# First attention of an audio tower: stationary values, scores with queries on partitions, softmax factor on GpSimd, new order of stages

### What does this kernel compute?

```python
def _L0_attn_ref(x, w_qkv, w_gates, w_out):
    ...
    qkv = jnp.einsum('bnf,fe->bne', x, w_qkv).reshape(b, n, 3, HEADS, DIM_HEAD)
    ...
    q = q * scale
    sim = jnp.einsum('bhid,bhjd->bhij', q, k)
    sim = SOFTCAP * jnp.tanh(sim / SOFTCAP)
    ...
    attn = jax.nn.softmax(sim, axis=-1)
    out = jnp.einsum('bhij,bhjd->bhid', attn, v)
    gates = jax.nn.sigmoid(jnp.einsum('bnf,fh->bhn', x, w_gates))[..., None]
    out = out * gates
    out = jnp.transpose(out, (0, 2, 1, 3)).reshape(b, n, HEADS * DIM_HEAD)
    return jnp.einsum('bne,ef->bnf', out, w_out)
```

```python
h = h + _L0_ffn_ref(_layernorm(h, axis=-1), ...)
h = h + _L1_attn_ref(_layernorm(h, axis=-1), ...)
h = h + _L1_ffn_ref(_layernorm(h, axis=-1), ...)
```

### What does the change do?

The scores exchange stationary and moving operand, so that queries lie on partitions. The denominator is now a reduction on VectorE over `probs` (new stage den); `fac` is (tanh + 1) over the denominator, and the half of the gate goes into the copy of the values (`scale=0.5`). GpSimd multiplies `probs` by `fac` (new stage nrm), VectorE transposes the result in 32x32 blocks to `probsT` (new stage pT), and in mix the values (32x64) are stationary and `probsT` (32 columns) moves. The result comes out with the head's dimensions on partitions, which is the layout that `out` needs: the stages oT on TensorE go, and ScalarE copies PSUM to `oT` directly (same name, 2 instructions as before). Mix has two parts instead of three (blocks 0, 1 and blocks 2, 3; each x32 program matmuls), and part 1 waits for part 0. Its results lie in banks 2 and 3 for both tiles, so the mix of a tile waits until the other's copies are done. The first halves get three banks (0, 1, 4), and the last pass has (2, 3) and, when the first halves are over, (2, 3, 4, 0). All lists in `ORDER` are new.

```diff
+FIRST, EARLY, EARLY_AFTER, LATE, LATE_AFTER = (0, 1, 4), (5, 6, 7), (5, 6, 7), (2, 3), (2, 3, 4, 0)
+ATT = ((2, 3), (2, 3))
+FILLER = 1
...
-        ln4_0.1 ln4_1.1 ln2_0.2 ln2_1.2 ln2_0.3 ln3_0.2 ln3_0.3 ln2_1.3 ln3_1.2 ln3_1.3 ones.3 ln4_0.2 ln4_0.3
...
+        nrm0.2 ln3_1.1 tok1.3 tokln1.3 tokln0.3 nrm1.2 ln4_1.1 ln4_0.1 ln2_0.2 nrm0.3 nrm1.3 ln2_1.2 ln2_0.3
...
+            def norm(j):
+                def stage(i):
+                    pool.wait_ge(f_ready[j], i + 1)
+                    p = probs[:, j].rearrange("p e c q -> p (e c) q")
+                    f = fac[:, :, :].rearrange("p e c -> p (e c)").unsqueeze(2).broadcast_to([P, H0, 32])
+                    nc.gpsimd.tensor_tensor(p, p, f, ALU.mult).then_inc(p_normed[j], 1)
+                return stage
...
-                        act.wait_ge(mix_done[j], 3 * (i - 1) + g + 1)
+                        act.wait_ge(mix_done[j], 2 * i)
                     b = ring1.ready(act, i, f"v{j}{g}")
-                    last = copy(v_aug[:, j, 6 * g:6 * g + heads, 0:DH0],
-                                b[:, 0:heads * DH0].rearrange("p (h d) -> p h d", d=DH0))
+                    last = nc.scalar.activation(v_s[:, j, 6 * g:6 * g + heads, :],
+                                                b[:, 0:heads * DH0].rearrange("p (h d) -> p h d", d=DH0), ACT.Copy,
+                                                scale=0.5)
...
-                    b = ring1.ready(act, i, f"oT{j}{g}")
-                    copy(oT[:, 4 * g:4 * g + 4, :],
-                         b.rearrange("p (k t) -> p k t", t=P)).then_inc(ring1.emptied(i, f"oT{j}{g}"), 1)
+                    act.wait_ge(mix_done[j], 2 * (i + 1))
+                    copy(oT[:, :, :].rearrange("p c (k b q) -> p b k c q", b=2, q=32)[:, g],
+                         att(j, g).rearrange("p (k c q) -> p k c q", k=2, q=32)).then_inc(o_copied[j], 1)
...
+            def den(j):
+                def stage(i):
+                    dve.wait_ge(exp_done, 2 * i + j + 1)
+                    st.done(nc.vector.tensor_reduce(rden[:, :, :], probs[:, j], AX.X, ALU.add), "den", j, i)
+                return stage
+
+            def fac_(j):
+                def stage(i):
+                    st.after("den", j, i)
                     ring1.read_out(dve, i, f"v{j}2")
...
+                    st.done(nc.vector.reciprocal(rden[:, :, :], rden[:, :, :]), "rden", j, i)
+                    st.after("rden", j, i)
+                    if i + j:
+                        dve.wait_ge(p_normed[1 - j], i + j)
+                    nc.vector.scalar_tensor_tensor(
+                        out=fac[:, :, :], in0=gate_t[:, j, :].rearrange("p (c e) -> p e c", e=2), scalar=1.0,
+                        in1=rden[:, :, :], op0=ALU.add, op1=ALU.mult).then_inc(f_ready[j], 1)
+                return stage
+
+            def probs_turned(j):
+                def stage(i):
+                    dve.wait_ge(p_normed[j], i + 1)
+                    if i:
+                        dve.wait_ge(mix_done[j], 2 * i)
+                    nc.vector.transpose(probsT[:, j].rearrange("p e c q -> p (e c q)"),
+                                        probs[:, j].rearrange("p e c q -> p (e c q)")).then_inc(p_turned[j], 1)
                 return stage
...
-                                      qkT[rows_, H0 // 2 + c, t], qkT[rows_, c, t], True, True)
+                                      qkT[rows_, c, t], qkT[rows_, H0 // 2 + c, t], True, True)
...
-                    for hd in range(6 * part, min(6 * part + 6, H0)):
-                        at = hd % 6 * (DH0 + 1)
-                        for g in range(4):
-                            q = slice(32 * g, 32 * g + 32)
-                            last = mm(att[q, hd // 6, at:at + DH0 + 1], probs[q, j, hd % 2, hd // 2, :],
-                                      v_aug[q, j, hd, :], True, True)
+                    if part == 0:
+                        pe.wait_ge(p_turned[j], i + 1)
+                        ring1.read_out(pe, i, *[f"v{j}{g}" for g in range(3)])
+                        if 2 * i + j:
+                            pe.wait_ge(o_copied[1 - j], 2 * (i if j == 0 else i + 1))
+                    else:
+                        pe.wait_ge(mix_done[j], 2 * i + 1)
+                    for hd in range(H0):
+                        e, c = hd % 2, hd // 2
+                        at = part * PAIR + 32 * c
+                        for b in range(2):
+                            q = slice(32 * (2 * part + b), 32 * (2 * part + b + 1))
+                            last = mm(att(j, b)[DH0 * e:DH0 * (e + 1), at:at + 32], v_s[q, j, hd, :],
+                                      probsT[q, j, e, c, :], True, True)
                     last.then_inc(mix_done[j], 1)
-                return stage
-
-            def oT_(j, g):
-                def stage(i):
-                    pe.wait_ge(o_ready, 2 * i + j + 1)
-                    b = ring1.claim(pe, i, f"oT{j}{g}")
-                    for k in range(4):
-                        c = 4 * g + k
-                        last = nc.tensor.transpose(b[:, k * P:(k + 1) * P], o_sb[:, c * P:(c + 1) * P], ident)
-                    last.then_inc(ring1.filled(i, f"oT{j}{g}"), 1)
                 return stage
```

More of the change, by code:

```diff
@@ L154, with __init__ @@
 class Ring:
-    def __init__(self, psum, banks, full, free, uses):
+    def __init__(self, psum, full, free, uses):
         self.psum, self.full_sem, self.free_sem, self.at = psum, full, free, {}
-        per = {}
-        for n, use in enumerate(uses):
-            b = banks[n % len(banks)]
-            self.at[use] = (b, per.get(b, 0))
-            per[b] = per.get(b, 0) + 1
+        held = [0] * len(full)
+        turn = list(range(len(full)))
+        for use, banks in uses:
+            b = min(banks, key=turn.index)
+            self.at[use] = (b, held[b])
+            held[b] += 1
+            turn.remove(b)
+            turn.append(b)
     def bank(self, i, use):
@@ L404, in split_name, with bank_uses @@
             return s, int(i or 0)
-        def uses(table, wanted):
-            return [(u, i) for s, i in map(split_name, ORDER["pe"]) if s in table and wanted(s, i) for u in table[s]]
-        ring1 = Ring(psum, (0, 1), full, free, uses(first_uses, lambda s, i: True))
-        early = Ring(psum, (5, 6, 7), full, free, uses({**prep_uses, **second_uses},
-                                                       lambda s, i: s in prep_uses or not which(i)))
-        late = Ring(psum, (2, 3, 4), full, free, uses(second_uses, lambda s, i: which(i)))
+        def bank_uses():
+            wanted, left = [], sum(split_name(token)[0] in first_uses for token in ORDER["pe"])
+            for s, i in map(split_name, ORDER["pe"]):
+                if s in first_uses:
+                    wanted += [((u, i), FIRST) for u in first_uses[s]]
+                    left -= 1
+                elif s in second_uses:
+                    wanted += [((u, i), (LATE if left else LATE_AFTER) if which(i) else EARLY if left else EARLY_AFTER)
+                               for u in second_uses[s]]
+                elif s in prep_uses:
+                    wanted += [((u, i), EARLY) for u in prep_uses[s]]
+            return wanted
+        ring1 = early = late = Ring(psum, full, free, bank_uses())
         prep = early
@@ L1566, in _ @@
                     ("xT", xT), ("tok", tok), ("out", out_))},
[L1567 to L1568 removed]
+                **{f"{s}{j}{h}": f(j, h) for j in range(2) for h in range(2) for s, f in (("s", scores),)},
+                **{f"mix{j}{h}": mix(j, h) for j in range(2) for h in range(2)},
                 "aT": aT, **{f"qk{m}": qk(m) for m in range(8)},
```

214 lines of the change are left out of this document (89 added, 125 removed).

### What did one profiled run look like?

One profiled execution on the slowest core, in us unless ns is written; L12 is line 12 of the kernel. 1 busy time (PEld: TensorE's weight loads), 2 busy tenths in 40 slices (PEclk: granted clock), 3 DMA queues, 4 the chain that ended last, 5 costly groups with the idle time before them and its releaser, 6 DMA issues.

```text
span 315.2 us, 11765 instructions
## 1 busy us (share of the span) xinstructions
PE 297.1 (94%) x5142; PEld 266.4 (85%) x5142; DVE 226.3 (72%) x481; ACT 128.0 (41%) x270; POOL 26.1 (8%) x49
## 2 busy tenths in 40 slices
PE   5589999899999999999999999999999999799797
PEld 4468998899888898999998899998988888688685
DVE  4769878796939585688757635736884778899992
ACT  2653556355543432344432433344232244243331
POOL 1021030000111200100003000000011200010000
PEclk9889999999999999999999999999999999999999
DMA  7997002200002000000000000000000100000001
GB/s 246 377 321 257 1 3 69 71 2 2 2 4 69 5 2 2 2 3 0 19 19 5 4 4 2 2 2 4 3 3 0 35 4 4 4 3 0 2 17 50
DMA packets 8821, 12.80 MB, mean 41 GB/s; under 512 B 826, under 2 KB 5698, under 8 KB 8772
## 3 DMA queue, kind: packets, MB, share of 16 engines
q1 hardware_dynamic: 8772, 12.06, 11.6%
HBM read 11.01 MB, written 1.05 MB: 38 GB/s over the span
## 4 chain that ended last, share of the span: by engine, by line
PE 88%; DVE 6%; issue 2%; DMA 1%; ACT 1%; POOL 0%; SPq 0%; ACTq 0%; DVEq 0%
PE psum L1230 79%; PE psum L1420 2%; PE psum L1442 2%; PE psum L1546 2%; DMA tokw_raw<-in_L_tok_W_dram 1%; PE psum L1326 1%; PE psum L1301 1%; PE psum L1523 1%; DVE xT_lo L867 1%; PE psum L1257 1%; DVE hha L862 1%; DVE qs L858 1%; DVE ln_st L913 1%; PE psum L1349 0%; DVE hha L854 0%
## 5 line engine op out<-in xcount | busy, mean ns | idle before, releaser
L556 POOL TENSOR_TENSOR ln_rs<-ln_mv,minus_half 128x1 f32<-128x1 f32 x40 | 24.5, 615 | 256.5 <-DVE ln_mv L916 256.5
L1230 PE MATMUL psum<-aT_hi,wqkv_hi 128*128 128x256 f32 x128 | 37.6, 293 | 0.0
L1230 PE MATMUL psum<-aT_lo,wqkv_hi 128*128 128x256 f32 x128 | 36.1, 282 | 0.0
L1230 PE MATMUL psum<-aT_hi,wqkv_lo 128*128 128x256 f32 x128 | 35.9, 280 | 0.0
L571 ACT ACTIVATE qkT<-psum 128x512 f32<-128x512 f32 x32 | 18.9, 595 | 31.6 <-PE psum L1230 31.5
L1230 PE MATMUL psum<-wout_s,oT 128*128 128x256 f32 x128 | 29.2, 381 | 0.0
L1230 PEld LDWEIGHTS psum<-wout_s,oT 128*128 128x128 f32 x128 | 23.7, 190 | 3.2
L1230 PEld LDWEIGHTS psum<-aT_hi,wqkv_hi 128*128 128x128 f32 x128 | 24.1, 188 | 0.9 <-issue 0.4
L1230 PEld LDWEIGHTS psum<-aT_lo,wqkv_hi 128*128 128x128 f32 x128 | 24.1, 188 | 0.1
L1230 PEld LDWEIGHTS psum<-aT_hi,wqkv_lo 128*128 128x128 f32 x128 | 24.1, 188 | 0.0
L1230 PE MATMUL psum<-bias_parts,pick_r 128*128 128x256 f32 (+1 forms) x40 | 16.2, 406 | 5.2 <-DVE xT_lo L867 4.8
(11 more groups left out here) (223 smaller groups left out, 733.7 us busy)
## 6 DMA issues: line engine op xcount, KB each, us to landing
x_in<-in_x_dram SPq DMA_DIRECT2D x4, 512.0 KB, 5.0
wqkv_raw<-in_L_attn_w_qkv_dram SPq DMA_DIRECT2D x4, 512.0 KB, 6.5
wout_s<-in_L_attn_w_out_dram SPq DMA_DIRECT2D x4, 256.0 KB, 3.2
out_dram<-res SPq DMA_DIRECT2D x8, 128.0 KB, 1.7
wqkv_raw<-in_L_attn_w_qkv_dram SPq DMA_DIRECT2D x1, 768.0 KB, 7.5
w_raw<-in_L_attn_W_qkv_dram SPq DMA_DIRECT2D x1, 768.0 KB, 10.3
wdn_raw<-in_L_ffn_w_down_dram SPq DMA_DIRECT2D x1, 704.0 KB, 9.1
tokw_raw<-in_L_tok_W_dram SPq DMA_DIRECT2D x1, 512.0 KB, 4.4
```

Of the source, the lines that this page charges most:

```text
L556: nc.gpsimd.tensor_tensor(ln_rs[:, s, k, j:j + 1], ln_mv[:, s, k, j, 1:2], minus_half[:, :], ALU.pow).then_inc(rstd_ready[f"{k}_{j}"], 1)
L1230: return nc.tensor.matmul(o_, a, b, start=first, stop=last)
```

### How fast was the old version?

| | us |
|---|---|
| median of 3 runs | 318.04 |
| lowest, highest | 316.02, 318.18 |
| profiled execution: span from first to last instruction | 315.2 |
| TensorE busy in it | 297.1 (94%) |
| VectorE busy | 226.3 (72%) |
| ScalarE busy | 128.0 (41%) |
| GpSimd busy | 26.1 (8%) |

### Faster or slower?

Faster: a run takes 1.2% less time than it did.

| | median of the runs, us | lowest to highest | ratio to the kernel before |
|---|---|---|---|
| before | 316.65 | 312.99 to 319.12, 20 runs | |
| after | 317.06 | 310.45 to 322.17, 20 runs | 0.9882 [0.9839, 0.9925] |
| before, measured a second time | 316.56 | 313.13 to 318.94, 23 runs | |
| after, measured a second time | 315.62 | 311.94 to 319.13, 12 runs | 0.9973 [0.9934, 1.0012] |

The ratio is taken over the fast runs alone, those up to 1.5% above the fastest of the same kernel, and of the changed kernel these are only 3 of the first 20 and 10 of the second 12. The profiled execution of the changed kernel has a span of 309.8 us and took 311.84 us. The forecast was 307.6 and 310.4.

The account below looks back on a forecast made before the run. TensorE was taken as the bound, VectorE only at the end. -6.8 + 0.4 + 0.5 - 1.0 - 0.7 = -7.6 us took the span from 315.2 to 307.6; plus 2.8, the median 310.4, own range 307 to 313, 8 in 10 304.5 to 316.

Parts of the forecast that it names:

- That TensorE bounds, and a microsecond there is one of the end: First attentions, before 240 us: a microsecond taken from TensorE brings the end forward by about a microsecond.
- Transposes, -6.8: 64 TensorE transposes removed from the path at 0.106 us each: 6.8 us less.
- Mix, 14.4 ns a record, +0.4: Mix matmuls: price a record stays 14.4 ns, wider load offsetting shorter stream; three more runs add 0.4 us.
- The rival of issue at 10.8 ns: Mix: wide load hides as well as the scores' does, 10.8 ns a record, 306.7 us; chance 0.15.
- that of tiles that exclude each other: Mix: two of four tiles exclude each other, 28 ns a record, 324.3 us, slower; chance 0.07.
- The rule of the Trainium skill: Mix: loads overlap matmuls only where row groups differ, 42 ns a record, 338.7 us; 0.01 of a 0.07 chance.
- Scores, +0.5: Scores with operands exchanged: same cost, but 12 runs instead of 8, at 0.13 us each, add 0.5 us.
- VectorE, ScalarE, GpSimd, and the new chain at nothing: Other engines from exp to mix: some 4 us of chain, hidden behind about 10 us of TensorE work; no cost.
- The rival of a new wait: GpSimd's product and the transposes behind it arrive late: TensorE waits 1 us in 8 tiles, 318.4 us; chance 0.12.
- the last rival: Kernel's end is VectorE's anyway: 3 of 7.6 us are lost, 313.4 us; chance 0.06.
- Start waits, -0.7: Kernel's start: reordering takes 0.7 us off TensorE's 4.8 us of waits for the input's low halves.
- The issue gaps fall in streams of small matmuls; smaller portions should lose fewer, and I take 1.0 us: TensorE's 2.6 us of gaps without a releaser in the profile: 1.0 us less.

Follow-up runs that it names:

- mix_moves16: Changed kernel with mix matmuls of pairs 1 to 3 moving 16 of the 32 query columns; about 316.8 us in one run.
- mix_stationary32: Changed kernel with mix matmuls of pairs 1 to 3 holding 32 of the 64 value columns; about 316.8 us in one run.
- the second pair: Both kernels run and profiled again unchanged: the kernel before 316.79 us, ratio 1.0028; the changed kernel 315.62 us, ratio 0.9973.
- before_shift160: Kernel before plus 40 tiny unused matmuls (160 records) between the first two token tiles; 333.82 us, ratio 1.0628.
- after_shift64: Changed kernel plus 16 tiny unused matmuls (64 records) between the first two token tiles; 310.6 us, ratio 0.9877.

### Why was the prediction right or wrong?

- **That TensorE bounds, and a microsecond there is one of the end:** right, by the rests. But TensorE did not stay full: it is busy 293.0 us where 290 was expected, and idles 0.9 us between 90 and 120 us and 1.7 between 180 and 210.
- **Transposes, -6.8:** right. 6.6 us by the rests, 4.5 for three quarters (5.1 by the forecast's price), and 5.6 against small instructions that cost 2.9 themselves.
- **Mix, 14.4 ns a record, +0.4:** right, 1.06 us a run for 1.05, and for the reason given: the wide load sets the price (mix_moves16, mix_stationary32). The rival of issue at 10.8 ns would make a run 0.82 us (64 x 10.8 ns and 0.13), that of tiles that exclude each other 1.92 us; both fail by the 1.06. The rule of the Trainium skill that was weighed there ("TensorE: Matmul & The Clock Gate", "The mechanism") gave 42 ns a record and 338.7 us; no run here agrees with it.
- **Scores, +0.5:** right within 0.1. In the trace after, runs of 128 records mostly take 1.29 us from start to start and undisturbed runs of 64 mostly 0.69, so a further run costs some 0.09 us and four some 0.4.
- **VectorE, ScalarE, GpSimd, and the new chain at nothing:** right. 1.78 us a tile, 0.598 for `oT`, 1.14 for the product (1.3 was taken), no wait for `probsT` in TensorE's list, and moving the product to VectorE changed nothing that can be told. The rival of a new wait falls. So does most of the last rival, that VectorE holds the end: TensorE's waits for VectorE behind 270 us were 2.4 us before (1.2 for `n_a`, 0.6 each for `n_b` and `bT_lo_b`) and are 3.5 now (2.4 and 1.1), 1.1 us more and not 3.
- **Start waits, -0.7:** mis-sized, to the good. `xT_lo` alone went from 4.8 to 1.8 us (4.2 to 2.1 in the second pair). All waits that are not "issue" sum to 14.0 before and 9.9 after (13.3 and 10.7 in the second pair), with a new one of 2.4 for `n_b` in it: -2.6 to -4.1 us.
- **"The issue gaps fall in streams of small matmuls; smaller portions should lose fewer, and I take 1.0 us":** this is the step that failed. In sign and size: -1.0 us was forecast, and the gaps grew by 2.9 to 4.8 us. The trace had shown where they fell but not why. They stand at every 256th instruction, and smaller portions do not help when 151 fewer instructions and a new order put other boundaries behind the fast streams. before_shift160 shows that this alone can cost 6%, after_shift64 that 64 instructions give the changed kernel back 5 us.
- **The clock was in no term.** Before, TensorE ran 3.4 and 6.8 us at 1.2 GHz in the two profiled executions, after, 6.8 and 10.2 us: +1.7 us in each pair by halves. The falls of the changed kernel came behind block gaps in small matmuls and behind the new wait of 2.4 us. That the gap or the wait is the cause is argued from this order alone.
- **The sum.** -6.8 + 0.4 + 0.5 and -2.6 to -4.1 for the waits is -8.5 to -10.0, against the rest's -9.4 to -10.0; then +4.6 to +6.4. That the first profiled execution came near the forecast (309.8 for 307.6) was luck: waits that shrank by more than was taken stood against gaps and clock that grew, and it is the shortest of the 13 at its clock.
- **The distance of 2.8 us between span and median** was carried over from three runs. The changed kernel's profiled execution lay 2.0 us over its span, its median 7.3 us (317.06 and 309.8).

The median that was forecast, 310.4, is what after_shift64 takes, 310.6. That does not make the forecast right for the kernel as it is. Its range of 8 in 10, 304.5 to 316, holds the profiled execution (311.84) and the second median (315.62), but not the first (317.06), and its own range of 307 to 313 holds neither median.

### What carries over to other kernels?

Number TensorE's instructions in the trace before you change how many there are: where "issue" gaps stand 256 apart, every insertion or removal moves all later block boundaries, and the effect can hide or invent a gain of a few per cent. Judge an edit of a long, full unrolled kernel by its rest (span less block gaps less half the time at the lower clock), or at several shifts, and only then by its time. Streams of hundreds of tiny matmuls are dear where they stand close together, since here a block of 256 instructions had to last some 3 to 4 us, in places more, to hide the fetch of the next.
